# First group's work beside the last query heads, the first pieces of the output projection split in attention's last step, and a doubled accumulator

## What was changed

The 12 lead-score units of groups 0, 1 and 2 go between the halves of the query heads 20 to 31, their minima and row shifts to VectorE and SyncE in the same loop, and the split of the first keys and values beside heads 14 to 19. Steps -2 and -1 are gone, and `attend` begins with group 0. In the steps of the last groups, the first three pieces of Wo and the first two groups' heads are loaded, and they are split in the very last step. `output` loads its other pieces as soon as the last product is made, splits one of them beside each piece, and has two accumulators, for even and odd batches. The loops over the query heads (from head 10 on for ScalarE and VectorE, 20 for TensorE, 8 for SyncE) and over the batches in `output` are written out. The diff, cut to its core:

```diff
+UPFRONT = LEAD + 1
+QRING, BRING = 4, 3
+VSTEPS = 5
+KSTEPS, KSTEP = 4, 512
+HEADROOM = 64.0
+ACOLS, BCOLS = 1024, KEYS - 1024
 EPS = 1e-5
 SCALE = 1.0 / float(np.sqrt(D))
+FIRST_WO = 3
...
-def first_load(eng, sh, n, k_scr, q_scr):
+FIRST_LOADS = 2 + UPFRONT
+
+
+def first_load(sp, sh, n, k_scr, v_scr, q_scr):
 
     if n == 0:
-        eng.dma_start(sh.kraw, k_scr[0, 0]).then_inc(sh.k_first, 16)
+        sp.dma_start(sh.kraw, k_scr[0, 0]).then_inc(sh.k_first, 16)
+    elif n == 1:
+        sp.wait_ge(sh.pad_zero, 1)
+        sp.dma_start(sh.vraw[:, 0:CHUNKS - 1, :], v_scr[0, 0, 0:CHUNKS - 1].rearrange("c p n -> p c n")).then_inc(sh.v_ld, 16)
+        sp.dma_start(sh.vraw[0:LAST, CHUNKS - 1, :], v_scr[0, 0, CHUNKS - 1, 0:LAST, :]).then_inc(sh.v_ld, 16)
     else:
-
+        g = n - 2
         for part in (HI, LO):
-            eng.dma_start(sh.q16[:, 0, part].rearrange("p (a n) -> p a n", a=2),
-                          q_scr[0, 0:2, :, part * TOK:(part + 1) * TOK].rearrange("a p n -> p a n")).then_inc(sh.q_ld[0], 16)
-
-
-def project(nc, sem, sh, x, ctx_t, wq, wk, wv, k_scr, v_scr, q_scr, m_scr, w_scr):
+            sp.dma_start(sh.q16[:, g, part].rearrange("p (a n) -> p a n", a=2),
+                         q_scr[0, 2 * g:2 * g + 2, :, part * TOK:(part + 1) * TOK].rearrange("a p n -> p a n")).then_inc(sh.q_ld[g], 16)
...
+class Entry:
+
+
+    def __init__(self, nc, stack):
+        self.os_ = stack.enter_context(nc.sbuf_tensor("o_split", [P, OS, 2, HID], F32R))
+        self.wo = stack.enter_context(nc.sbuf_tensor("first_wo_split", [P, FIRST_WO, 4 * HID], F32R))
+
...
+def lead_piece(nc, pe, sh, sa, n, piece):
+
+    g, u, j = n // UNITS, n % UNITS, n // (UNITS * HEAD)
+    if piece == 0:
+        if u == 0:
+            pe.wait_ge(sh.q_ld[g % QRING], 32 * (g // QRING + 1))
+            if g % HEAD == 0:
+                pe.wait_ge(sh.k_hi, KSTEPS * (j + 1))
+    if n:
+        pe.wait_ge((sh.amin_done, sh.bmin_done)[piece], n)
+    for lo in (0, 512):
+        cols = min(512, KCOLS - 1024 * piece - lo)
+        last = nc.tensor.matmul(sa[:, piece, lo:lo + cols], sh.queries_of(g)[:, HI, u * P:(u + 1) * P],
+                                sh.ks[:, j % 2, HI, 1024 * piece + lo:1024 * piece + lo + cols], start=True, stop=True)
+    last.then_inc((sh.a_done, sh.b_done)[piece], 1)
+
+
+def least_of(nc, dve, sh, sa, n, piece):
+
+    dve.wait_ge((sh.a_done, sh.b_done)[piece], n + 1)
+    nc.vector.tensor_reduce(sh.mins[:, n // UNITS % 2, piece, n % UNITS:n % UNITS + 1], sa[:, piece, 0:(ACOLS, BCOLS)[piece]], AX.X, ALU.min).then_inc((sh.amin_done, sh.bmin_done)[piece], 1)
+
+
+def shifts_of(nc, dve, sh, g):
+
+    b = g // (HEAD * KVH)
+    dve.wait_ge(sh.amin_done, UNITS * (g + 1))
+    dve.wait_ge(sh.bmin_done, UNITS * (g + 1))
+    nc.vector.tensor_tensor(sh.least_all[:], sh.mins[:, g % 2, 0], sh.mins[:, g % 2, 1], ALU.min).then_inc(sh.least_done, 1)
+    dve.wait_ge(sh.least_done, g + 1)
+    if g >= 2:
+        dve.wait_ge(sh.m_st[g % 2], 16 * (g // 2))
+    nc.vector.tensor_tensor(sh.mrow[:, g % 2], sh.least_all[:], sh.lift[:, b], ALU.add).then_inc(sh.m_done, 1)
+
+
+def spread_of(sp, sh, r_scr, g):
+
+    sp.wait_ge(sh.m_done, g + 1)
+    sp.dma_start(r_scr[g].rearrange("u q -> q u"), sh.mrow[:, g % 2], allow_slow_non_contiguous=True).then_inc(sh.m_st[g % 2], 16)
+    sp.wait_ge(sh.m_st[g % 2], 16 * (g // 2 + 1))
+    if g >= BRING:
+        sp.wait_ge(sh.ev_done, CHUNKS * (g - BRING + 1))
+    sp.dma_start(sh.mb[:, g % BRING], r_scr[g].rearrange("u q -> (u q)").partition_broadcast(P)).then_inc(sh.mb_ld[g % BRING], 16)
+
+
...
+        LEADS_AT = HEADS - UPFRONT * UNITS
+
...
             def store_queries(t):
                 for par in range(2):
@@ -325,12 +480,17 @@
             sp.wait_ge(o_done, OUTS * (B + 1))
             sp.wait_ge(xt_copied, B + 1)
             for par in range(2):
-                sp.wait_ge(q_st[par], 32)
-            for n in range(FIRST_LOADS):
-                first_load(sp, sh, n, k_scr, q_scr)
-                store_queries(4 + n)
-            with sp.Fori(4 + FIRST_LOADS, HEADS // 2) as t:
+                sp.wait_ge(q_st[par], 16 * (UPFRONT + 1))
+            for n in range(2):
+                first_load(sp, sh, n, k_scr, v_scr, q_scr)
+            store_queries(4)
+            for n in range(2, FIRST_LOADS):
+                first_load(sp, sh, n, k_scr, v_scr, q_scr)
+            for t in range(5, HEADS // 2):
                 store_queries(t)
+                g = (unit(2 * t + 1) or 0) // UNITS
+                if unit(2 * t + 1) == UNITS * g + UNITS - 1:
+                    spread_of(sp, sh, r_scr, g)
 
         @block.scalar
         def _(act):
@@ -425,14 +585,21 @@
...
-            take_q(HEADS - 1, HEADS // 2 - 1, 1)
+            for h in range(2 * PLAIN, HEADS):
+                if h < HEADS - 1:
+                    hi_of_wq(h + 1, (h + 1) // 2, (h + 1) % 2)
+                take_q(h, h // 2, h % 2)
+                if k_part(h) is not None:
+                    act.wait_ge(sh.k_first, 16)
+                    act.wait_ge(sh.scales_done, 3)
+                    keys_hi(nc, sh, 0, k_part(h))
+                if v_part(h) is not None:
+                    act.wait_ge(sh.v_ld, 32)
+                    values_hi(nc, sh, 0, v_part(h))
 
         @block.vector
         def _(dve):
@@ -574,21 +741,43 @@
                                                    scalar=sh.q_fit[:], in1=qrows[:, par, 2 * half:2 * half + 2, HI, :],
                                                    op0=ALU.mult, op1=ALU.subtract).then_inc(q_taken, 1)
 
-            with dve.Fori(0, HEADS // 2 - 1) as t:
+            def scales_of_all():
...
-            nc.vector.tensor_scalar(sh.score_scale[:, B:2 * B], sh.tops[:, B:2 * B], sh.q_top[:], -1.0, ALU.mult, ALU.mult).then_inc(sh.scales_done, 1)
-            lo_of_q(HEADS - 1, HEADS // 2 - 1, 1)
+            for h in range(2 * PLAIN, HEADS):
+                if h < HEADS - 1:
+                    lo_of_wq(h + 1, (h + 1) // 2, (h + 1) % 2)
+                lo_of_q(h, h // 2, h % 2)
+                if h == SCALES_AT:
+                    scales_of_all()
+                if k_part(h) is not None:
+                    keys_lo(nc, dve, sh, 0, k_part(h))
+                if v_part(h) is not None:
+                    values_lo(nc, dve, sh, 0, v_part(h))
+                if unit(h) is not None:
+                    for piece in range(2):
+                        least_of(nc, dve, sh, sa, unit(h), piece)
+                    if unit(h) % UNITS == UNITS - 1:
+                        shifts_of(nc, dve, sh, unit(h) // UNITS)
 
         @block.tensor
         def _(pe):
@@ -654,28 +843,29 @@
 
 
             pe.wait_ge(xt_copied, B + 1)
-            with pe.Fori(0, HEADS // 2) as t:
+            def q_half(t, par, half):
+                pe.wait_ge(o_max, OUTS * (B + 1) + KVH + 2 * par + half + 1)
+                pe.wait_ge(q_taken, 4 * t + (2 * par + half + 1))
+                split_matmul(nc, op[:, 2 * par + half, :], lambda a, kc: wqs[:, par, a, kc, :],
+                             lambda a, kc: xt[:, a, kc, half * 512:(half + 1) * 512], range(KC)).then_inc(q_done, 1)
+
+            with pe.Fori(0, LEADS_AT // 2) as t:
                 for par in range(2):
-                    h = 2 * t + par
                     pe.wait_ge(wq_lo, 2 * t + (par + 3))
                     for half in range(2):
-
-                        pe.wait_ge(o_max, OUTS * (B + 1) + KVH + 2 * par + half + 1)
-                        pe.wait_ge(q_taken, 4 * t + (2 * par + half + 1))
-                        split_matmul(nc, op[:, 2 * par + half, :], lambda a, kc: wqs[:, par, a, kc, :],
-                                     lambda a, kc: xt[:, a, kc, half * 512:(half + 1) * 512], range(KC)).then_inc(q_done, 1)
+                        q_half(t, par, half)
+            for h in range(LEADS_AT, HEADS):
+                pe.wait_ge(wq_lo, h + 3)
+                for half in range(2):
+                    q_half(h // 2, h % 2, half)
+                    lead_piece(nc, pe, sh, sa, unit(h), half)
...
         def lead(i, u):
 
-            return UNITS * (i + LEAD) + u if 0 <= i + LEAD < GROUPS else None
+            return UNITS * (i + LEAD) + u if UPFRONT <= i + LEAD < GROUPS else None
...
+                    if i == FIRST_AT and u < FIRST_WO:
+                        pool.wait_ge(st_done, CHUNKS * FIRST_AT)
+                        pool.dma_start(first_raw[u].rearrange("p (h n) -> p h n", h=2),
+                                       wo[2 * u * D:(2 * u + 2) * D, :].rearrange("(h p) n -> p h n", p=P)).then_inc(sh.w_first[u], 16)
...
-            load_q(1)
-            sp.wait_ge(pad_zero, 1)
-            load_q(2)
+            load_k(1)
+            for par in range(2):
+                sp.wait_ge(sh.q_st[par], 16 * (HEADS // 2 + 1))
             load_q(3)
-            load_v(0)
-            load_k(1)
-            for i in range(-LEAD, GROUPS + 1):
+            for i in range(GROUPS + 1):
```

(101 more changed lines are left out.)

325 lines of the change are left out of this document (170 added, 155 removed).

## The computation

```python
# B = 4 batches, 256 tokens, hidden 512, context of 1601, 32 query heads, 4 key/value heads of 128
def _L0_xattn_ref(latents, context, Wq, Wk, Wv, Wo):
    ...
    hidden_states = jnp.concatenate([context, latents], axis=1)
    q = (latents @ Wq).reshape(b, q_len, N_KV_HEADS, N_GROUPS, HEAD_DIM)
    k = (hidden_states @ Wk).reshape(b, kv_len, N_KV_HEADS, HEAD_DIM)
    v = (hidden_states @ Wv).reshape(b, kv_len, N_KV_HEADS, HEAD_DIM)
    scores = jnp.einsum('bqhgd,bkhd->bhgqk', q, k) * scale
    attn = jax.nn.softmax(scores.astype(jnp.float32), axis=-1).astype(q.dtype)
    out = jnp.einsum('bhgqk,bkhd->bqhgd', attn, v)
    return out.reshape(b, q_len, N_HEADS * HEAD_DIM) @ Wo
...
x = x + _L0_xattn_ref(_layernorm(x), ctx_4096, Wq, Wk, Wv, Wo)
x = x + _L0_ffn_ref(_layernorm(x), ...)   # gate, up and down in int8-like quantized form, 256 wide
```

## Where the time went without the edit

| what | value |
|---|---|
| profiled execution | 2332.74 us, span 2330.6 us |
| busy share of TensorE (PE), VectorE (DVE), ScalarE (ACT), GpSimd (POOL) | 96%, 78%, 66%, 51% |
| PE busy in 500 to 520 us, clock | 20.00 us, 1.00 |
| PE busy in 520 to 540 / 540 to 560 / 560 to 580 us, clock | 6.47 / 11.27 / 13.80 us, 0.59 / 0.64 / 0.91 |
| PE busy in 580 to 600 us, clock | 19.59 us, 1.00 |
| PE busy in 2050 to 2070 / 2070 to 2090 us, clock | 12.32 / 13.36 us, 0.91 / 0.74 |
| PE busy in 2110 to 2130 us, clock | 12.64 us, 0.87 |
| DMA share, 2070 to 2090 / 2090 to 2110 / 2110 to 2130 us | 0.88 / 0.87 / 0.81 |
| longest waits of PE after 2055 us | 13.2 us for the first split of Wo, 7.4 us for the first sum of the feed-forward, 10.4 us in the last feed-forward |
| DMA of the keys of one key/value head (929 KB) | 7.4 us to landing (median) |

### Its profile

The page is one execution under the profiler, slowest core; times in us unless marked ns, Lnnn a source line. Parts: engine busy times, 40 slices in busy tenths (PEclk is TensorE's granted clock), DMA queues, the critical chain, the costliest instruction groups (busy, mean ns, idle before and its releaser), DMA issues.

```text
span 2330.6 us, 50251 instructions
## 1 busy us (share of the span) xinstructions
PE 2234.4 (96%) x18768; PEld 1627.1 (70%) x18768; DVE 1817.7 (78%) x2806; ACT 1545.4 (66%) x2751; POOL 1191.1 (51%) x1070
## 2 busy tenths in 40 slices
PE   8999999995999999999999999999999999978995
PEld 6888878871676666766666667666666666767774
DVE  4454433347999999999999999999999999747776
ACT  4333223334888888888888888888888888854231
POOL 1000001102777777777777777777777777842000
PEclk9999999997999999999999999999999999989997
DMA  7454335433222322232213222322232222155330
GB/s 258 158 182 155 119 105 174 146 129 77 44 55 45 75 45 58 45 75 45 59 45 75 45 59 45 70 50 59 45 64 56 58 45 41 21 164 184 93 96 31
DMA packets 330742, 197.78 MB, mean 85 GB/s; under 512 B 180580, under 2 KB 293380, under 8 KB 330532
## 3 DMA queue, kind: packets, MB, share of 16 engines
q1 hardware_dynamic: 320004, 157.59, 26.3%
q0 software_dynamic: 10528, 37.37, 5.3%
HBM read 128.68 MB, written 66.22 MB: 84 GB/s over the span
## 4 chain that ended last, share of the span: by engine, by line
PE 61%; ACT 12%; DVE 11%; issue 7%; POOL 5%; DMA 3%; SPq 0%; DVEq 0%; POOLq 0%; another core or an unknown queue 0%; ACTq 0%
PE projected L44 21%; PE out_acc L885 15%; PE scores_t L870 14%; PE attn_acc L1512 6%; ACT probs_t L922 5%; POOL probs_t L778 5%; PE lead_scores L858 4%; DVE scores_below L998 4%; ACT probs L913 4%; DVE piece_mins L978 3%; ACT values_hi L945 1%; DMA raw_area<-heads_scratch 1%; PE gate_up_psum L1486 1%; DVE values_lo L1018 0%; DMA row_shift_scratch<-row_shift 0%
## 5 line engine op out<-in xcount | busy, mean ns | idle before, releaser
L778 POOL TENSOR_TENSOR probs_t<-probs,probs_t 128x512 f16<-128x512 f32 (+1 forms) x960 | 1106.4, 1160 | 422.5 <-ACT probs_t L922 407.7
L913 ACT ACTIVATE probs<-scores_below,score_scales 128x512 f32<-128x512 f32 (+1 forms) x960 | 686.3, 715 | 237.8 <-DVE scores_below L998 232.0
L885 PE MATMUL out_acc<-values_hi,probs_t 128*128 128x129 f16 (+1 forms) x7680 | 808.1, 220 | 1.2 <-POOL probs_t L778 1.2
L885 PEld LDWEIGHTS out_acc<-values_hi,probs_t 128*128 128x128 f16 (+1 forms) x7680 | 623.7, 97 | 112.9 <-POOL probs_t L778 1.9
L885 PE MATMUL out_acc<-values_lo,probs_t 128*128 128x128 f16 (+1 forms) x3840 | 701.5, 218 | 0.0
L998 DVE TENSOR_TENSOR scores_below<-scores_t,row_shifts_all 128x512 f32<-128x512 f32 (+1 forms) x960 | 644.2, 675 | 45.0 <-PE scores_t L870 40.1
L978 DVE TENSOR_REDUCE piece_mins<-lead_scores 128x1 f32<-128x1024 f32 (+1 forms) x512 | 570.0, 1115 | 34.9 <-PE lead_scores L858 31.4
L922 ACT ACTIVATE probs_t<-probs 128x512 f16<-128x512 f32 (+1 forms) x960 | 589.1, 614 | 0.0
L885 PEld LDWEIGHTS out_acc<-values_lo,probs_t 128*128 128x128 f16 (+1 forms) x3840 | 377.5, 98 | 111.3
L870 PE MATMUL scores_t<-queries_pair,keys_pair 128*128 128x512 f16 (+1 forms) x1440 | 391.2, 380 | 11.8 <-DVE scores_below L998 11.5
L870 PE MATMUL scores_t<-queries_pair_more,keys_pair 128*128 128x512 f16 (+1 forms) x1440 | 389.9, 379 | 5.8 <-DVE scores_below L998 2.8
(11 more groups left out here) (172 smaller groups left out, 2146.3 us busy)
## 6 DMA issues: line engine op xcount, KB each, us to landing
queries_scratch<-q_rows SPq DMA_DIRECT2D x32, 512.0 KB, 2.9
row_shifts_all<-row_shift_scratch SPq DMA_DIRECT2D x64, 256.0 KB, 4.7
heads_scratch<-out_rows_turned SPq DMA_DIRECT2D x256, 64.0 KB, 3.7
raw_area<-heads_scratch SPq DMA_DIRECT2D x64, 256.0 KB, 2.7
fresh_area<-keys_scratch SPq DMA_DIRECT2D x16, 929.0 KB, 7.4
values_scratch<-kv_slots SPq DMA_DIRECT2D x56, 256.0 KB
fresh_area<-values_scratch SPq DMA_DIRECT2D x16, 896.0 KB
keys_scratch<-kv_slots SPq DMA_DIRECT2D x48, 256.0 KB
```

The source lines that it names most:

```text
L778: nc.gpsimd.tensor_tensor(pt[0:n, g % 2, c, LO, :], pe_[0:n, m % ERING, :], pt[0:n, g % 2, c, HI, :], ALU.subtract).then_inc(lo_done, 1)
L885: last = nc.tensor.matmul(oacc[:, n % 2, 0:cols], pt[0:r, g % 2, c, p, u * P:(u + 1) * P], rhs[0:r, j % 2, c, 0:cols], start=c == 0 and te ...
L913: nc.scalar.activation(pe_[0:n, m % ERING, :], dt[0:n, m % DRING, :], ACT.Exp, scale=sh.score_scale[0:n, B + b:B + b + 1]).then_inc(e_done, 1)
```

## On the chip

About level: a run takes 0.37% less time than it did.

The kernel takes 2325.69 us (median of 7 runs, 2325.28 to 2327.18) beside 2333.88 us before in the same series: ratio 0.9963, 95% interval 0.9953 to 0.9974. By the ratio that is 8.6 us less (by the medians 8.2), where 28 were forecast. The profiled span falls by 7.3 us, from 2330.6 us.

The account below looks back on a forecast made before the run. The prediction took TensorE to bound the kernel almost everywhere except at two seams; 13 us at the first, 14 us at the second and 1 us at later batches sum to 28 us less, so 2305 us, range 2294 to 2316.

Parts of the forecast that it names:

- The projection ends near 532 us: First seam: 12 units of lead scores, four matmuls about 0.9 us, move the query projection's end from 521.0 to near 532 us.
- the way to the other side: First seam: SyncE's three waits of about 10.9 us hold up query stores, 32 us, kernel 2337 us; chance of slower 0.03.
- Group 0 could then start at once, held only by late second keys at 552 us: First seam: keys wait behind group 2's row shifts, land near 552 us; products start near 568 us, gain 13 us.
- the 22 us that the prediction called possible: First seam: the possible gain was some 22 us, of which 13 us were forecast.
- the forecast's own 535 us: First seam: the row shifts of group 2 were to be known near 535 us.
- the 568 of the prediction: First seam: the products of group 0 were to start near 568 us, instead of 580.7 us before.
- the row that showed 10.86 us: First seam: profile row of the kernel before, giving SyncE's wait for the row shifts' landing, 10.86 us for group 0.
- Two pieces start right behind the products: Second seam: two output pieces (5.5 us) follow the last products at once; then the heads' loads set 3 us per piece.
- The first batch ends near 2116, the third piece of the second starts near 2121: Second seam: first output batch ends near 2116 us; second batch's third piece starts near 2121 instead of 2135.6, gain 14 us.
- The second accumulator lets two pieces through: Output stage: two pieces of the next batch run before the feed-forward's sum; 1 us gained at later batches.

## Afterwards

### Why the prediction was wrong

The forecast was 28 us less: 13 us from the first seam (between the query projection and attention) and 15 us from the second (between attention and the output stage). By the traces 6.4 to 6.7 and about 0.6 us came, by the times 8.6 in all (interval 6.1 to 11.0). The direction was right, and the size missed in both terms, most of all in the second. The main cause is that TensorE's earlier work was counted as time won, while what TensorE waits for next hardly came sooner. At the second seam the output's first matmul began 7.6 us sooner against the end of attention, but the feed-forward's first sum, from which a chain of about 14 us on other engines runs, only 2.8 us, and from that sum to the end the kernel took 2.3 us longer. At the first seam SyncE's round trip of the last row shifts held every engine for 14.06 us.

- "The projection ends near 532 us", lead scores and all: right in size, short by the stores. A query head went from 5.44 to 6.29 us, 10.2 us for twelve, as forecast (about 11). But the projection ended at 537.1 us. SyncE waited for the row shifts of group 0 to land (issued 485.57, read back 496.72) with the next stores of queries behind them. ScalarE had to wait 4.20 us for a free row buffer, TensorE 2.41 us for VectorE, and the next matmuls ran at the low level of the clock in part: two lead matmuls in 1.03 us instead of 0.60, half a head in 4.44 instead of 3.10. The prediction named this as the way to the other side and gave it 32 us. With no wait of SyncE left in the loop the last lead came 3 to 6 us sooner.
- "Group 0 could then start at once, held only by late second keys at 552 us": this mechanism failed at the first seam. The scores themselves began only at 551.1 us. All engines leave a stage together, and SyncE's part of the projection still held the round trip of group 2's row shifts: known at 540.6 us, written, 9.4 us to landing, read back at 550.2 us. TensorE waited 14.06 us. With that trip alone moved into attention, the wait was 4.14 us, and the scores began 0.5 us behind VectorE's last work; the products came 9.6 to 12.6 us sooner, and the ratio to the kernel before was 0.9930 instead of 0.9963. With the keys alone loaded sooner, the products of group 0 didn't come sooner (117.2 us behind the first lead scores, against 114.8 to 117.8). With all three waits of SyncE taken out (the third is that of the stores, above), they began after 98.5 us, and the ratio was 0.9906. So about the 22 us that the prediction called possible existed (580.5 less 558.7 in that trace), and the change took 6.4 of them.
- Why 6.4 us and not 13 at the first seam is another matter, and here luck hid part of the error. Late keys at 552 us and a held stage ask for nearly the same time: by the forecast's own 535 us for the row shifts, 10.9 us for their trip, 0.6 us and the 20.5 us from scores to products that were measured where the keys weren't late, the estimate is 567 us, beside the 568 of the prediction. What came 6 us later is what both start from: the row shifts were known at 540.6 us and not at 535, since the projection ended late. The keys were split 7.0 us behind the issue of their load, where 5 were reckoned; the shorter trip (9.4 us) made up for part of that.
- The trip of the row shifts was costed from the row that showed 10.86 us, and that was about right, but only in SyncE's order, not as a hold on everybody. This store of 2 KB, written turned, took 10 to 11.2 us to the read-back for groups 0 and 1 and 9.4 us for group 2. The Trainium skill, "DMA: Bandwidth & Descriptors", section "Two DMAs through the same engine are not ordered", has the issuing engine wait on the first DMA's semaphore before it issues one that depends on it; the trace agrees, as SyncE issues the read-back 9.4 us after the store. The wait can't go, so its place is what matters.
- "Two pieces start right behind the products": they began 5.5 us later, again because of the stage's end. The output's first matmul waited for it, and SyncE's last four issues (2058.12 to 2060.70 us) held it. With these moved, the wait was 2.53 us. The gain at the start was 7.6 us (13.16 less 5.52).
- "The first batch ends near 2116, the third piece of the second starts near 2121": the prediction counts from the end of attention at 2063.5 us, which came at 2056.7 in the kernel after. Against that end, the batch was done after 57.4 us instead of 52.5, all of it the late start, and the third piece started after 66.9 us instead of 57.5. (Its own terms, 5.5 us and fourteen pieces of 3 us, give 2111 and not 2116.) The third piece waited 4.06 us for its heads, which VectorE split only behind the first sum. That sum needs x, x is loaded only when all 16 remaining weight pieces are split, and those were split one beside each matmul piece until the last: x was issued at 2114.6 us, and the sum began at 2119.7. With the last weights split two at a time, the sum came about 3.5 us sooner. From the turning of the last heads to the first sum the change saved 2.8 us (65.2 to 62.3), and a start 3 us sooner didn't shorten that.
- "The second accumulator lets two pieces through": it did, and counting the third piece's earlier start as time won is the step that failed at the second seam. Between the first sum and the transposes of the feed-forward lie 13.8 to 14.3 us of VectorE's, ScalarE's and GpSimd's work, and four pieces fill 11.2 us of it in any order. TensorE ran ahead, waited 4.06 and 2.50 us, and ran the pieces behind these waits in 4.61 and 4.58 us instead of about 2.9. With one accumulator the ratio was 0.9971 (0.9959 to 0.9983), beside 0.9963 with two: the times don't tell the two apart. In the traces it took 200.6 us from the first sum to the end with one, 203.6 with two (202.1 to 203.7 in other kernels with two) and 201.3 before the change.
- Bound to the clock: the mean granted clock was 0.83 of full speed at 2120 to 2140 us in the kernel after, where TensorE had the two waits just named, and 0.58 at 540 to 560 us, in and behind the wait of 14.06 us. The Trainium skill, "TensorE: Matmul & The Clock Gate", section "Why this matters for your kernels", advises to avoid idle gaps between bursts of matmuls. The traces agree in the main: pieces that ran in part at the low level (1.2 GHz) followed the waits of 4.06 and 2.50 us. But not every such wait was followed by one: in the kernel with one accumulator a wait of 2.27 us was followed by a piece of 2.99 us in one batch and of 4.59 us in the next.

What stays open: the second seam is explained less well than the first. No experiment made the whole kernel faster there. With the first sum 3.5 us sooner the ratio was 0.9974, with the start 3 us sooner 0.9957, both within the noise of 0.9963, so that the chain behind the sum is what limits this stretch is read from the traces and not shown by a time. Nor is it known how the 2.8 us saved divide between the three pieces of Wo and the two heads split early, and the earlier start of the loads. No kernel without that part was run.

### What to carry to other kernels

When work moves from one stage into another, look at what the last instruction of every engine in the first stage waits for, the DMA queue's engine above all. A round trip through DRAM that was harmless in the middle of a stage holds all engines at its end; issue its first half, do other queue work, and read back later, or leave it to the next stage.

A resource that lets TensorE run ahead (a second accumulator, an earlier first piece) brings time only if the next thing it waits for also comes sooner. Read the next wait before counting the gain: here it was a chain of 14 us on other engines, and the early pieces only turned one wait into two.

### What the runs showed of the hardware

- The store of one group's row shifts, 2 KB in turned order, took 9.4 to 12.1 us at the first seam, from its issue to the read-back that waits for its landing, over all kernels. Beside the transfer of the second keys it took 11.2 us in one kernel and 9.5 and 9.9 us in two others, so that transfer isn't shown to be what lengthens it. A query store of 512 KB landed in 3.0 us.
- Attention's first scores began 0.5 to 0.6 us behind the last thing that any engine still did in the projection: SyncE's read-back at 550.2 to 550.5 us (scores at 551.1), or, with that moved away, VectorE's row shifts at 547.7 and 537.8 us (scores at 548.2 and 538.3).
- At the boundary of the first two batches of the output, one wait of 9.85 us was followed by three pieces in 10.46 us, 2.1 us more than three take later (8.32 us), and two waits of 4.06 and 2.50 us by single pieces of 4.61 and 4.58 us, about 3.3 us more in all than at full speed (2.9 to 3.0 us each). These are one execution each.
